# All seventeen down products in three rounded passes, with the gated product kept in PSUM

### What does this kernel compute?

```python
x = layernorm(x + attention(x, w_qkv))
scores = sigmoid(x @ gate_w.T)
combine = top 8 of (scores + expert_bias), scores normalised, times 2.826, 0 elsewhere
hg, hu = x @ w_gate[e].T, x @ w_up[e].T              # for each expert e
y = sum over e of combine[e] * ((silu(hg) * hu) @ w_down[e].T)
y = y + (silu(x @ shared_gate.T) * (x @ shared_up.T)) @ shared_down.T
x = layernorm(x + y)
```

### Which lines change?

The hidden rows of every net are now split, and every down product is three passes. GpSimd multiplies silu by the expert's weight; VectorE multiplies that by the up rows and writes the product over them in their PSUM bank. ScalarE rounds from that bank and VectorE subtracts from it. TensorE may refill an up bank (a ring of three) when the split is done, where before it could when the product with silu was done. The down weights are loaded and split with the gate and up weights during the attention stage, and the down product comes three steps after its net instead of four.

```diff
-SPLITS = EXPERTS // 2
-SPLIT_RING = 4
+NET = 3
+SPLIT_RING = 6
...
-    LAG = 4
-    RING = 6
+    LAG = 3
...
 # GpSimd, step s
-                        pool.wait_ge(gated_done, NETS * b + s + 1)
+                        pool.wait_ge(silu_done, NETS * b + s + 1)
...
-                        pool.tensor_tensor(hidden[:, s % RING, :], gated[:, s % UP_RING, :], r.weights[:, e, :],
-                                           ALU.mult).then_inc(hidden_done, 1)
+                        pool.tensor_tensor(scaled[:, s % UP_RING, :], silu[:, s % UP_RING, :], r.weights[:, e, :],
+                                           ALU.mult).then_inc(scaled_done, 1)
...
 # ScalarE
-                act.copy(hidden_high[:, j % SPLIT_RING, :], hidden[:, n % RING, :]).then_inc(hidden_highs, 1)
+                act.copy(hidden_high[:, n % SPLIT_RING, :], ps_up[n % UP_RING][:]).then_inc(hidden_highs, 1)
...
-                    if splits(s):
-                        round_hidden(b, s - 2, first)
+                    if s > 0:
+                        round_hidden(b, s - 1, first)
...
 # VectorE
-                dve.tensor_tensor(hidden_low[:, j % SPLIT_RING, :], hidden[:, n % RING, :],
-                                  hidden_high[:, j % SPLIT_RING, :].bitcast(F32), ALU.subtract
+                dve.wait_ge(hidden_highs, NETS * b + n + 1)
+                dve.tensor_tensor(hidden_low[:, n % SPLIT_RING, :], ps_up[n % UP_RING][:],
+                                  hidden_high[:, n % SPLIT_RING, :].bitcast(F32), ALU.subtract
                                   ).then_inc(hidden_split, 1)
...
-                dve.tensor_tensor(dst, silu[:, s % UP_RING, :], ps_up[s % UP_RING][:], ALU.mult).then_inc(gated_done, 1)
+            def weigh_up(b, n):
+
+                if n == 0:
+                    dve.wait_ge(silu_done, NETS * b + 1)
+                    src = silu[:, 0, :]
                 else:
...
+                    dve.wait_ge(scaled_done, EXPERTS * b + n)
+                    src = scaled[:, n % UP_RING, :]
+                dve.wait_ge(up_ready, NETS * b + n + 1)
+                dve.tensor_tensor(ps_up[n % UP_RING][:], src, ps_up[n % UP_RING][:], ALU.mult
+                                  ).then_inc(hidden_done, 1)
 
             def body(b, first=False, last=False):
                 for s in range(STEPS):
-                    if s <= LAST:
-                        gate_up(b, s, first)
+                    if s > 1:
+                        split_hidden(b, s - 2)
+                    elif s == 0 and not first:
+                        split_hidden(b - 1, LAST)
+                    if s > 0:
+                        weigh_up(b, s - 1)
...
 # TensorE
-                    pe.wait_ge(gated_done, NETS * (b + db) + n + 1)
+                    pe.wait_ge(hidden_split, NETS * (b + db) + n + 1)
...
+                high, low = hidden_high[:, n % SPLIT_RING, :], hidden_low[:, n % SPLIT_RING, :]
+                pe.wait_ge(hidden_highs, NETS * b + n + 1)
+                pe.matmul(ps_y[:], nets_low[:, n, 2, :], high, start=n == 0, stop=False)
+                pe.matmul(ps_y[:], nets_high[:, n, 2, :], high, start=False, stop=False)
+                pe.wait_ge(hidden_split, NETS * b + n + 1)
+                pe.matmul(ps_y[:], nets_high[:, n, 2, :], low, start=False, stop=n == LAST).then_inc(down_done, 1)
```

More of the change, by code:

```diff
@@ L162, in slot_loads, with build @@
     return DMA * 2 * (units - (g == 0))
-def build(nc, x, xT, w_qkv, w_unit, w_nets, w_downs, gate_wT, expert_bias, out):
+def build(nc, x, xT, w_qkv, w_unit, w_nets, gate_wT, expert_bias, out):
     q_rows = nc.dram_tensor("q_rows", [HEADS, ROWS, SEQ], F32).ap()
@@ L177, in build @@
         stream = keep("stream", [P, BATCHES * TILES, HIDDEN])
[L178 to L183, removed]
+        nets_high = keep("nets_high", [P, NETS, NET, P], F32R)
+        nets_low = keep("nets_low", [P, NETS, NET, P], F32R)
         ident = keep("ident", [P, P])
@@ L187, in build @@
         f = FirstNet(nc, whole, c)
[L188 to L191, removed]
+        attend = attention(nc, whole, r, c, f, stream, nets_high, nets_low, ident,
+                           x_tiles, xT, w_qkv, w_unit, w_nets, gate_wT, expert_bias, q_rows, k_rows)
+        feed = feed_forward(nc, whole, r, c, f, stream, nets_high, nets_low, ident, out_tiles)
         block = whole.enter_context(nc.Block())
@@ L260, in __init__ @@
         self.consts_loaded = sem("consts_loaded")
-        self.downs_loaded = sem("downs_loaded")
-        self.downs_high_made = sem("downs_high_made")
-        self.downs_split = sem("downs_split")
         self.moments_ready = [sem("moments_in"), sem("moments_out")]
@@ L529, in load_weights, with attention @@
                  ).then_inc(r.weights_loaded[i], DMA)
-def attention(nc, whole, r, c, f, stream, nets_high, nets_low, nets_down, downs_high, downs_low, ident, x_tiles, xT,
-              w_qkv, w_unit, w_nets, w_downs, gate_wT, expert_bias, q_rows, k_rows):
+def attention(nc, whole, r, c, f, stream, nets_high, nets_low, ident, x_tiles, xT,
+              w_qkv, w_unit, w_nets, gate_wT, expert_bias, q_rows, k_rows):
     with ExitStack() as ctx:
@@ L560, in attention @@
         shift = sb("shift", [GROUP * TILES, 2, P], F32R)
-        net_raw = sb("net_raw", [P, 2 * P])
+        net_raw = sb("net_raw", [P, NET * P])
         ps_bank = c.ps_bank + [c.ps_turned]
@@ L671, in load_consts @@
                              ).then_inc(r.consts_loaded, DMA)
-                sp.dma_start(nets_down[:].rearrange("p n d -> p (n d)"), w_downs).then_inc(r.downs_loaded, DMA)
             def body(b, first=False, last=False):
@@ L748, in load_net @@
             def load_net(e):
-                pool.dma_start(net_raw[:], w_nets[:, bass.ds(e * 2 * P, 2 * P)]).then_inc(net_loaded, DMA)
+                pool.dma_start(net_raw[:], w_nets[:, bass.ds(e * NET * P, NET * P)]).then_inc(net_loaded, DMA)
             def split_net(e):
@@ L754, in split_net @@
                 pool.wait_ge(net_loaded, DMA * (e + 1))
-                pool.tensor_tensor(high, net_raw[:], r.ones[:, 0:2 * P], ALU.mult).then_inc(net_high, 1)
+                pool.tensor_tensor(high, net_raw[:], r.ones[:, 0:NET * P], ALU.mult).then_inc(net_high, 1)
                 pool.wait_ge(net_high, e + 1)
@@ L758, in split_net @@
                 pool.wait_ge(net_split, e + 1)
[L760 to L768, removed]
             def body(b, first=False, last=False):
@@ L793, in body @@
                         add_context(pool, c, stream, 2 * b, b, 0, not first)
-                    if last and g == 3:
-                        split_downs()
                     if first and g > 0:
@@ L1170, in attention, with feed_forward @@
         return Programs(sync, gpsimd, scalar, vector, tensor)
-def feed_forward(nc, whole, r, c, f, stream, nets_high, nets_low, nets_down, downs_high, downs_low, ident,
-                 out_tiles):
+def feed_forward(nc, whole, r, c, f, stream, nets_high, nets_low, ident, out_tiles):
     STEPS = NETS + 1
-    LAG = 4
-    RING = 6
+    LAG = 3
     LAST = NETS - 1
@@ L1185, in before @@
         return (0, n) if n >= 0 else (-1, n + STEPS)
-    def splits(s):
-        n = s - 2
-        return n > 0 and n % 2 == 1
     with ExitStack() as ctx:
@@ L1199, in feed_forward @@
         silu = sb("silu", [P, UP_RING, SEQ])
-        gated = sb("gated", [P, UP_RING, SEQ])
-        hidden = sb("hidden", [P, RING, SEQ])
+        scaled = sb("scaled", [P, UP_RING, SEQ])
         yT = sb("yT", [P, SEQ])
@@ L1213, in feed_forward @@
         silu_done = sem("silu_done")
-        gated_done = sem("gated_done")
+        scaled_done = sem("scaled_done")
         hidden_done = sem("hidden_done")
@@ L1226, in feed_forward @@
         LN_IN, TURN_X1, COPY_X1T, GATE, ROUTE, TURN_COMBINE, COPY_COMBINE = 1, 5, 5, 6, 7, 14, 14
-        COPY_Y, TURN_Y, SUM_Y, LN_OUT = 3, 5, 6, 13
+        COPY_Y, TURN_Y, SUM_Y, LN_OUT = 2, 4, 5, 13
         def sync(sp):
@@ L1240, in body @@
                     for i in range(4):
-                        sp.wait_ge(hidden_done, EXPERTS * b + 4 * (i + 1))
+                        sp.wait_ge(scaled_done, EXPERTS * b + 4 * (i + 1))
                         load_weights(sp, r, i)
@@ L1257, in body @@
                             pool.wait_ge(r.weights_loaded[e // 4], DMA * (b + 1))
-                        pool.wait_ge(gated_done, NETS * b + s + 1)
-                        db, n = before(s, RING)
+                        pool.wait_ge(silu_done, NETS * b + s + 1)
+                        db, n = before(s, UP_RING)
                         if not (first and db < 0):
-                            pool.wait_ge(down_done, NETS * (b + db) + n + 1)
-                        pool.tensor_tensor(hidden[:, s % RING, :], gated[:, s % UP_RING, :], r.weights[:, e, :],
-                                           ALU.mult).then_inc(hidden_done, 1)
+                            pool.wait_ge(hidden_done, NETS * (b + db) + n + 1)
```

(45 more changed lines are left out.)

### Where does the old version spend its time?

The page is one execution under the profiler, slowest core; times in us unless marked ns, Lnnn a source line. Parts: engine busy times, 40 slices in busy tenths (PEclk is TensorE's granted clock), DMA queues, the critical chain, the costliest instruction groups (busy, mean ns, idle before and its releaser), DMA issues.

```text
span 690.9 us, 13789 instructions
## 1 busy us (share of the span) xinstructions
PE 670.3 (97%) x3632; PEld 373.6 (54%) x3632; DVE 577.2 (84%) x1109; ACT 450.8 (65%) x860; POOL 359.9 (52%) x405
## 2 busy tenths in 40 slices
PE   7899999999999999999999999999999999999995
PEld 3333343443433443334335777777777777777773
DVE  7979999999999999999954777978788797978564
ACT  2277888888889898888897545445454545445431
POOL 3042533526335253344335867766766867766673
PEclk8579999999999999999999999999999999999998
DMA  5344242423324142251305041140606032150601
GB/s 166 105 155 139 93 157 67 142 69 102 114 84 133 61 137 79 84 161 32 113 3 225 21 197 50 56 205 0 260 0 259 1 144 116 37 222 0 261 0 31
DMA packets 33368, 73.98 MB, mean 107 GB/s; under 512 B 3616, under 2 KB 13088, under 8 KB 29120
## 3 DMA queue, kind: packets, MB, share of 16 engines
q1 hardware_dynamic: 32528, 71.46, 29.5%
q0 software_dynamic: 816, 2.23, 1.1%
HBM read 57.69 MB, written 15.47 MB: 106 GB/s over the span
## 4 chain that ended last, share of the span: by engine, by line
PE 84%; DVE 9%; issue 2%; POOL 2%; ACT 2%; DVEq 0%; POOLq 0%; ACTq 0%
PE ps_sum L1021 16%; PE ps_bank L1001 11%; PE ps_bank L1420 10%; PE ps_k L1454 9%; DVE maxima L921 8%; PE ps_k L1420 7%; PE ps_bank L1417 5%; PE ps_k L1008 5%; PE ps_k L1417 4%; PE ps_turned L1001 4%; PE ps_k L1450 2%; PE ps_k L1447 2%; PE ps_k L1448 2%; PE ps_turned L1049 1%; PE ps_bank L1049 1%
## 5 line engine op out<-in xcount | busy, mean ns | idle before, releaser
L875 ACT ACTIVATE probs<-ps_k 128x512 f32<-128x512 f32 x500 | 265.6, 604 | 46.1 <-PE ps_k L1008 43.3
L921 DVE TENSOR_REDUCE maxima<-ps_bank 128x1 f32<-128x512 f32 x384 | 245.5, 682 | 19.5 <-PE ps_bank L1001 13.1
L1262 POOL TENSOR_TENSOR hidden<-gated,weights 128x512 f32<-128x512 f32 x128 | 188.3, 1488 | 92.7 <-DVE gated L1371 82.3
L1008 PE MATMUL ps_k<-q_aug,k_aug 32*128 32x512 f32 x500 | 161.7, 491 | 0.6
L1001 PE MATMUL ps_bank<-k_aug,q_aug 32*128 32x512 f32 x384 | 138.2, 499 | 6.2 <-DVE maxima L921 4.7
L1021 PE MATMUL ps_sum<-probs,v_ones 128*32 128x512 f32 x1024 | 138.2, 612 | 0.3 <-ACT probs L875 0.3
L1001 PEld LDWEIGHTS ps_bank<-k_aug,q_aug 32*128 32x128 f32 x384 | 57.3, 191 | 108.9 <-DVE maxima L921 84.2
L732 POOL TENSOR_TENSOR shift<-shift_raw,ones 16x128 fp32r<-16x128 f32 x31 | 13.9, 447 | 186.4 <-ACT shift_raw L840 186.4
L1307 ACT ACTIVATE silu<-ps_k 128x512 f32<-128x512 f32 x64 | 38.3, 598 | 80.8 <-PE ps_k L1420 80.6
L921 DVE TENSOR_REDUCE maxima<-ps_turned 128x1 f32<-128x512 f32 x128 | 86.9, 679 | 2.2 <-PE ps_bank L1001 1.9
L1371 DVE TENSOR_TENSOR gated<-silu,ps_bank 128x512 f32<-128x512 f32 x80 | 53.6, 683 | 30.2 <-PE ps_bank L1420 16.5
(11 more groups left out here) (150 smaller groups left out, 939.9 us busy)
## 6 DMA issues: line engine op xcount, KB each, us to landing
weights<-combine_rows SPq DMA_DIRECT2D x32, 1024.0 KB, 7.8
k_aug<-k_rows SPq DMA_DIRECT2D x31, 256.0 KB, 2.6
q_aug<-q_rows SPq DMA_DIRECT2D x31, 256.0 KB, 3.0
q_rows<-qk_high SPq DMA_DIRECT2D x16, 256.0 KB, 2.9
k_rows<-qk_high SPq DMA_DIRECT2D x16, 256.0 KB, 3.1
net_raw<-w_nets POOLq DMA_DIRECT2D x17, 128.0 KB, 2.4
xT_sb<-xT SPq DMA_DIRECT2D x8, 256.0 KB, 2.9
q_rows<-qk_low SPq DMA_DIRECT2D x8, 256.0 KB, 3.0
```

Source lines behind the costliest of these rows:

```text
L875: act.activation(probs[:, t, h, :], score_slot(i, last)[:], ACT.Exp, scale=ATT_SCALE).then_inc(exp_done, 1)
L921: dve.tensor_reduce(maxima[:, parity, TILES * h + t:TILES * h + t + 1], bank("q", (i - UNIT * AHEAD) % SCORES)[:], AX_X, ALU.max).then_inc ...
L1008: return pe.matmul(score_slot(i, last)[:], k_aug[rows, g, t * P:(t + 1) * P], q_aug[rows, g, :], start=True, stop=True).then_inc(scores_k, 1)
L1262: pool.tensor_tensor(hidden[:, s % RING, :], gated[:, s % UP_RING, :], r.weights[:, e, :], ALU.mult).then_inc(hidden_done, 1)
```

### How long did it take before?

| What | Value |
| --- | --- |
| time, median of 3 runs | 691.33 us (689.03 to 692.84) |
| span of the profiled execution | 690.9 us |
| TensorE (PE) busy | 670.3 us, 97% |
| VectorE (DVE) busy | 577.2 us, 84% |
| ScalarE (ACT) busy | 450.8 us, 65% |
| GpSimd (POOL) busy | 359.9 us, 52% |

### What happened to the run time?

The edit cost 6.0% of the run time.

The changed kernel takes 732.96 us (median of 4 runs, 732.74 to 734.8) against 691.65 us of the kernel before on the same chip (median of 4): a ratio of 1.060, 95% interval 1.057 to 1.063. It is 41.3 us slower.

The account below looks back on a forecast made before the run. VectorE's loop of product, rounding and split was taken as the bound: 34 us of work plus 8 of waits, 42 us a batch against 39. Seven batches losing 4.2 us each, 29 us, on 691 gave 720 us, range 702 to 737.

Parts of the forecast that it names:

- its saving of 1.4 us a batch: Feed-forward stage, TensorE: nine fp32 down products at 0.85 us become three passes totalling 0.69 us, saving 1.4 of 39.03 us.
- the 37.6 us a batch: Feed-forward stage: TensorE's forecast time for a batch after the change, above VectorE's 34 us of work.
- VectorE's load of 34 us a batch: Feed-forward stage: 17 products and 17 splits at 0.68 us, 23.2 us, plus 11 us of other VectorE work.
- Ten plain steps: Of a batch's 18 steps, those without other VectorE work during ScalarE's rounding; VectorE idles about 0.7 us each, 7 us.
- The routing step: Feed-forward step where VectorE loses about 1 us more a batch, as the routing's exponential stands behind a rounding on ScalarE.
- A loss of 4.2 us a batch: Feed-forward stage: seven batches with other VectorE work lose about 4.2 us each, 29 us.
- the 1 us that the last batch was to give back: Last feed-forward batch: with little else on VectorE, it gains 1 us instead of losing time.
- VectorE's loop: VectorE weighs net n, ScalarE rounds it, VectorE splits it, then weighs n+1; a batch takes 42 us, at times 43, against 39.
- the short loop: Feed-forward plain steps: the forecast's loop of weighing, rounding and splitting on VectorE and ScalarE, idling VectorE about 0.7 us each.

### Why was the prediction right, and where it was not?

The forecast was 720 us, between 702 and 737, because VectorE would be held in a loop of product, rounding and split; 732.96 us were measured. The direction holds and the loop is there; the sum was 13 us short, and this loop is not the whole cause.

**The main cause.** The kernel is slower because the change ties VectorE, ScalarE, GpSimd and TensorE into loops in which each waits for the next in the order of its own queue, so that neither TensorE nor VectorE stays busy. With the same work, and only three orders turned (VectorE's product of the next net before this net's split, TensorE's gate rows one net early, ScalarE's silu before its rounding), the kernel took 701.8 us: 31.2 of the 41.3 us went with the orders. What the last 9 to 10 us are was not settled.

**TensorE set the pace, and its saving of 1.4 us a batch would not show.** Nothing of it shows in the period of a batch, which rises from 39.0 to 44.9 us, while TensorE falls from 97% busy to 92%. With the three orders turned TensorE was busy 37.99 us of 40.3 us, near the 37.6 us a batch that had been forecast.

**VectorE's load of 34 us a batch.** It measured 33.98 us, and a split with one operand in PSUM took 0.69 us where 0.68 had been taken.

**Ten plain steps lose about 0.7 us each.** In the stretch read, splits waited 0.65 to 0.73 us each for ScalarE's rounding, 6.9 us a batch against 7 forecast.

**The routing step loses about 1 us more.** This term was sized too low: VectorE waits 2.2 us there, because the exponential stands behind a rounding and a table load of 1.28 us. With some 1.8 us of smaller waits (for the scale of the layer norm, for GpSimd, in the engine's own issue), VectorE idles 10.9 us a batch where 8 had been summed, and the period grew by 5.8 us where 4.2 had been forecast. Over six periods that is 10 us; the first batch, counted like the others, lost 7.7 us, and 0.7 us were lost ahead of this stage. The last stretch gave 0.9 us back, as forecast.

**A loss of 4.2 us a batch.** This does not follow from the forecast's own terms: a batch of 42 us is 3.0 above 39.03, and one of 43 is 4.0 above it, which over seven batches, less the 1 us that the last batch was to give back, gives 711 to 718 us and not 720. The 4.2 us are more than the terms give, and it is luck that this brought the sum nearer to the measured time.

**VectorE's loop becomes the bound, and TensorE waits for the banks.** This was read as one limit and is several of nearly one length. With VectorE's order turned alone, its waits before the split fell to nothing and 3.5 us came back: a wait of no smaller size moved ahead of the product, for GpSimd, whose input was late because TensorE's gate rows stand behind work that waits for a split. With TensorE's gate rows one net early alone, 7.7 us came back; with both, 17.3. With the product written to SBUF and the up banks freed at the product instead, the short loop stayed and the kernel took 757.58 us (one run), in part because the split, from SBUF, took 0.81 us on average. A loop that the trace shows as the bound tells what the kernel waits for now, not what it would gain without it.

**Not the load.** With rounding and split left out for nine of 17 nets, VectorE's busy share is 70%, below the 83% of the kernel before, and the kernel still took 711.6 us: VectorE waited for the remaining roundings and for GpSimd.

### What carries over to other kernels?

When engines run their queues in order, follow one item through all of them and add the durations around each loop before work is moved to an engine with spare time; a busy share, as the 81% of VectorE here, does not say by itself whether the engine can take more. Where a wait disappears and the time does not, look for the same sum of idle time ahead of another operation, and turn the orders together. An operation that needs only early data should stand ahead of one that waits for a late result, in each queue.

### What did the runs show of the hardware?

In these runs the VectorE subtraction of 128x512 with both operands in SBUF took up to 1.69 us when it started while GpSimd worked and 0.69 otherwise; with one operand in PSUM it took 0.69 us at most in either case. Timeline of the run with the product in SBUF:

```profile
565.02 1.29 POOL L1234 TENSOR_TENSOR scaled<-silu,weights 128x512 f32<-128x512 f32 x1 [6.04 <-ACT silu L1280]
...
565.39 1.47 DVE L1325 TENSOR_TENSOR hidden_low<-hidden,hidden_high 128x512 fp32r<-128x512 f32 x1 [1.67 <-ACT hidden_high L1262]
...
573.17 0.69 DVE L1325 TENSOR_TENSOR hidden_low<-hidden,hidden_high 128x512 fp32r<-128x512 f32 x1 [0.76 <-ACT hidden_high L1262]
573.72 1.31 POOL L1234 TENSOR_TENSOR scaled<-silu,weights 128x512 f32<-128x512 f32 x1 [0.76 <-ACT silu L1280]
```

The first split starts while GpSimd is at work (until 566.31 us) and takes 1.47 us; the second is nearly done when GpSimd starts, and takes 0.69 us. All splits of 400 to 700 us by tile (times: ns least/median/most), in the run with the product in SBUF and in the changed kernel:

```profile
L1325 DVE TENSOR_TENSOR hidden_low<-hidden,hidden_high x107: 675/693/1691, 400.8 to 699.8; 128x512 fp32r<-128x512 f32 x107
```

```profile
L1324 DVE TENSOR_TENSOR hidden_low<-ps_bank,hidden_high x74: 675/692/694, 401.1 to 695.2; 128x512 fp32r<-128x512 f32 x74
L1324 DVE TENSOR_TENSOR hidden_low<-ps_k,hidden_high x41: 654/691/693, 404.8 to 698.4; 128x512 fp32r<-128x512 f32 x41
```

Of the 107, the 76 that started while no GpSimd operation ran took 0.69 us at most. With the operand in PSUM none took more than 694 ns, and 42 of those 115 started while GpSimd worked. The Trainium skill, page "SBUF — State Buffer", section "SBUF: two separate sides", says that a VectorE operation with two SBUF inputs and a GpSimd operation that reads SBUF exclude each other for the whole instruction; the 1.47 us beside 0.69 fit that. So the place of the product in PSUM helped the change: with the product in SBUF it took 757.58 us (one run) instead of 732.96, although its up banks came free earlier.
